# Projecting keys' and values' last 64 channels on separate array rows, and turning 32-bit units

### What is the reference?

```python
# x (2048 x 256), ctx (1601 x 192), Wkv (192 x 1024), 8 heads of 64 channels
x = layernorm(x)
x = x / max(x); x = (x - mean) * rsqrt(var + eps) * g_norm
q = x @ Wq
k, v = split(ctx @ Wkv)                 # by heads
k, v = [null_k, k], [null_v, v]         # 1602 keys
q = q / max(norm(q), 1e-12) * q_scale
k = k / max(norm(k), 1e-12) * k_scale
attn = softmax(q @ k.T * 8, masked)     # then attn @ v, @ Wo, layernorm, gate, residual, experts
```

### Which lines change?

- The last 64 channels of a context tile are copied beside themselves by GpSimd (`double_rest`), so that after turning they lie on partitions 0 to 63 and 64 to 127. The weights of keys for these channels lie on partitions 0 to 63, those of values on 64 to 127. Keys' and values' matmuls on them follow each other.
- The null key enters by one matmul of one row in the last tile, the null value by a DMA into `v`.
- Key projections rotate over three PSUM places; values have one. The copy of keys to SBUF is gone: units are read from PSUM. ScalarE copies values first, then squares.
- Units stay in 32 bits and are turned in 32 bits three steps after their projection. The two 16-bit halves are made from the turned result. The keys' channel scale is applied there, one factor for each partition (`scale_col`), and no longer on GpSimd for each tile.
- Sums of squares are taken a step later than before; the statistics of x are spread over 9 steps instead of 8, and centring of x begins a step later.
- `Wkv` is loaded by ScalarE's queue.

```diff
@@ GpSimd
+            def double_rest(i):
+                first = CTX_PARTS[i]
+                end = CTX_PARTS[i + 1] if i + 1 < len(CTX_PARTS) else KT
+                pool.wait_ge(in_ctx[i] if first < KT - 1 else in_ctx_tail, 16)
+                pool.tensor_copy(ctx_sb[:, first:end, CC:C], ctx_sb[:, first:end, P:CC]).then_inc(ctx_doubled, 1)
...
-                if n < KT:
-                    link(pool.tensor_tensor(inv_norm[b][:, :], norm_sq[b][:, :], minus_half[:, 0:H], ALU.pow))
-                    pool.tensor_tensor(row_scale[b], inv_norm[b][:, :].unsqueeze(2).to_broadcast([P, H, D]),
-                                       scale_qk[:, :].unsqueeze(1).to_broadcast([P, H, D]), ALU.mult
-                                       ).then_inc(scale_ready, 1)
...
+                pool.tensor_tensor(inv_norm[b][:, :], norm_sq[b][:, :], minus_half[:, 0:H], ALU.pow
+                                   ).then_inc(scale_ready, 1)
                 if n == 0:
+                    double_rest(2)
+                    double_rest(3)
                     later_constants()
-                if n == 1 + NT // 2:
+                if n == STATS_STEPS - 1:
                     x_deviations()
@@ ScalarE
+                if n < KT:
+                    act.activation(v[:, n, :], v_projection, ACT.Copy).then_inc(v_kept, 1)
                 act.activation(squares[n % 2], projection(n), ACT.Square).then_inc(squared, 1)
...
+            def high_half(n):
+                act.wait_ge(unit_turned, n + 1)
...
+                act.activation(turned_to(n, HIGH), turned_unit(n), ACT.Copy if n >= KT else ACT.Identity,
+                               scale=1.0 if n >= KT else scale_col[:, 0:1]).then_inc(high_kept, 1)
...
             for s in range(NU + 4):
+                if s >= 4:
+                    high_half(s - 4)
+                if 0 <= s - (KT - 2) < NT:
+                    centre_x(s - (KT - 2))
                 if s < NU:
                     square(s)
-                if 2 <= s < NU + 2:
-                    high_halves(s - 2)
-                if s >= 4:
-                    keep_turned(s - 4)
-                if 0 <= s - (KT - 3) < NT:
-                    centre_x(s - (KT - 3))
@@ TensorE
+                if 3 <= n < KT + 3:
+                    pe.wait_ge(unit_ready, n - 2)
                 if n < KT:
-                    if n >= 2:
-                        pe.wait_ge(kv_kept, n - 1)
-                    for half in range(2):
-                        cols = slice(half * INNER, (half + 1) * INNER)
-                        pe.matmul(pairbank[b][:, cols], chunk1T[b], wkv1[:, cols], start=True, stop=False)
-                        last = pe.matmul(pairbank[b][:, cols], chunk2T[b][0:C2 + 1, :], wkv2[0:C2 + 1, cols],
-                                         start=False, stop=True)
+                    outs = (projection(n), v_projection)
+                    for half, out in enumerate(outs):
+                        if half == 1 and n >= 1:
+                            pe.wait_ge(v_kept, n)
+                        pe.matmul(out, chunk1T[b], wkv1[:, half * INNER:(half + 1) * INNER], start=True, stop=False)
+                    for half, out in enumerate(outs):
+                        channels = slice(half * C2, (half + 1) * C2)
+                        last = pe.matmul(out, chunk2T[b][channels, :], wkv2[channels, :], start=False,
+                                         stop=(half == 1 or n < KT - 1))
...
-            def turn_halves(n):
...
+            def turn_unit(n):
+                pe.wait_ge(unit_ready, n + 1)
...
+                for pair in range(PAIRS):
+                    last = pe.transpose(turned_unit(n)[:, pair, :], unit[n % NH][:, pair * P:(pair + 1) * P], ident[:, :])
...
-                if s >= 4:
-                    turn_halves(s - 4)
+                if s >= 3:
+                    turn_unit(s - 3)
@@ VectorE
-                if n < KT:
-                    dve.tensor_copy(chunk1T[b], bank[b][:, 0:P])
-                    last = dve.tensor_copy(chunk2T[b][0:C2, :], bank[b][0:C2, P:2 * P])
...
+                dve.tensor_copy(turnedT[b], bank[b][:, 0:C]).then_inc(turnT_ready, 1)
...
+            def low_half(n):
+                dve.wait_ge(high_kept, n + 1)
                 if n < KT:
...
+                    ins = dve.scalar_tensor_tensor(turned_to(n, LOW), turned_unit(n), scale_col[:, 0:1],
+                                                   turned_to(n, HIGH), ALU.mult, ALU.subtract)
                 else:
...
+                    ins = dve.tensor_tensor(turned_to(n, LOW), turned_unit(n), turned_to(n, HIGH), ALU.subtract)
...
             for s in range(NU + 4):
                 if s + 1 < NU:
                     copy_turned(s + 1)
+                if 1 <= s <= NU:
+                    sum_squares(s - 1)
                 if 2 <= s < NU + 2:
                     units(s - 2)
-                if s < NU:
-                    sum_squares(s)
-                if 3 <= s < NU + 3:
-                    low_halves(s - 3)
-                if s - 4 >= KT:
-                    keep_turned(s - 4)
+                if s >= 4:
+                    low_half(s - 4)
...
-                if 1 <= s < 1 + NT // 2:
-                    token_stats(2 * s - 2)
-                    token_stats(2 * s - 1)
-                if s == 1 + NT // 2:
+                if 1 <= s <= STATS_STEPS:
+                    for t in range((s - 1) * NT // STATS_STEPS, s * NT // STATS_STEPS):
+                        token_stats(t)
+                if s == STATS_STEPS:
                     token_variances()
```

More of the change, by code:

```diff
@@ L58, in flamingo_block @@
     NU = KT + NT
+    STATS_STEPS = KT - 4
     assert D == 64 and C == 2 * P and P < CC < 2 * P and H * 2 * D == 1024 and QB == 4 * P
@@ L123, in flamingo_block @@
         wkv1 = part(2 * INNER)
-        wkv2 = part(2 * INNER)
+        wkv2 = part(INNER)
         qflat = q_later[:, :, :, :].rearrange("p a b c -> p (a b c)").bitcast(F32)
@@ L133, in flamingo_block, with turned_to @@
         x3 = [part(C) for _ in range(3)]
-        keys = [part(INNER) for _ in range(2)]
-        unit = [part(INNER) for _ in range(2)]
+        NH = 3
+        unit = [part(INNER) for _ in range(NH)]
         squares = [part(INNER) for _ in range(2)]
-        row_scale = [part(INNER).rearrange("p (h d) -> p h d", h=H) for _ in range(2)]
-        NH = 3
-        halves = [part(H * D).bitcast(F16).rearrange("p (o n) -> p o n", o=2) for _ in range(NH)]
         HIGH, LOW = 0, 1
-        def queries_of(t, half):
+        def turned_to(n, half):
+            if n < KT:
+                return kT[:, :, half, n * P:(n + 1) * P]
+            t = n - KT
             block = q_now[:, :, :] if t < TQ else q_later[:, t // TQ - 1, :, :]
@@ L173, in flamingo_block @@
         scale_qk = sb("scale_qk", [P, D])
+        scale_pair = sb("scale_pair", [P, 2 * D])
+        scale_col = sb("scale_col", [P, 1])
+        null_row = sb("null_row", [1, INNER])
+        null_place = sb("null_place", [1, P])
         scale_max = sb("scale_max", [P, 1])
@@ L236, in flamingo_block @@
         in_ctx = [sem(f"in_ctx{i}") for i in range(len(CTX_PARTS) - 1)]
-        in_ctx_tail, in_wkv1, in_wkv2, in_nullk, in_nullv = (
-            sem(n) for n in ("in_ctx_tail", "in_wkv1", "in_wkv2", "in_nullk", "in_nullv"))
+        in_ctx_tail, in_wkv1, in_wkv2k, in_wkv2v, in_nullk, in_nullv = (
+            sem(n) for n in ("in_ctx_tail", "in_wkv1", "in_wkv2k", "in_wkv2v", "in_nullk", "in_nullv"))
         in_wq, in_gnorm, in_qs, in_ks, in_mask1, in_mask2 = (
@@ L250, in flamingo_block @@
                              "wq_scaled", "wg_scaled", "wgT_kept"))
-        turned, turnT_ready, projected, squared, kv_kept, norm_ready, scale_ready, unit_ready = (
-            sem(n) for n in ("turned", "turnT_ready", "projected", "squared", "kv_kept", "norm_ready",
+        turned, turnT_ready, projected, squared, v_kept, norm_ready, scale_ready, unit_ready = (
+            sem(n) for n in ("turned", "turnT_ready", "projected", "squared", "v_kept", "norm_ready",
                              "scale_ready", "unit_ready"))
-        hi_ready, lo_ready, turned16, kept16a, kept16b = (
-            sem(n) for n in ("hi_ready", "lo_ready", "turned16", "kept16a", "kept16b"))
+        ctx_doubled = sem("ctx_doubled")
+        unit_turned, high_kept, low_kept = (sem(n) for n in ("unit_turned", "high_kept", "low_kept"))
         x_stats, x_rstd, x_factor, x3_ready = (sem(n) for n in ("x_stats", "x_rstd", "x_factor", "x3_ready"))
@@ L294, in projection @@
         def projection(n):
-            if n < KT:
-                return pairbank[n % 2][:, 0:INNER]
-            half = (n - KT) % 2
-            return pairbank[(n - KT) // 2 % 2][:, half * INNER:(half + 1) * INNER]
+            at = (n + 2) % 3 if n < KT else (n - KT) % 4
+            return pairbank[at // 2][:, at % 2 * INNER:(at % 2 + 1) * INNER]
+        v_projection = pairbank[1][:, INNER:2 * INNER]
         def norm_step(pair):
```

(123 more changed lines are left out.)

26 lines of the change are left out of this document (5 added, 21 removed).

### What does the profiler show before the change?

How to read it: one execution, slowest core, us unless ns; L and a number is a source line. 1 busy time by engine, 2 the same in 40 slices (tenths; PEclk the granted TensorE clock), 3 DMA queues, 4 the chain that set the end, 5 groups by cost and what they waited for, 6 DMA issues and landing times.

```text
span 643.9 us, 10816 instructions
## 1 busy us (share of the span) xinstructions
PE 599.6 (93%) x3471; PEld 282.3 (44%) x3472; DVE 469.2 (73%) x736; ACT 386.8 (60%) x532; POOL 178.7 (28%) x196
## 2 busy tenths in 40 slices
PE   5999999999999999999999999999999944899996
PEld 3454454333333432342443243252243422799995
DVE  1798899868888769879868888967987864233332
ACT  1477988866666466766556766637666211466662
POOL 0888998000000034103007102006201122022232
PEclk9999999999999999999999999999999955999999
DMA  8700000000000000004100002200000998433330
GB/s 220 263 2 0 2 1 1 3 16 17 1 17 17 2 17 17 1 19 153 59 16 16 0 16 82 65 0 0 0 0 31 355 348 312 110 106 102 84 87 22
DMA packets 25416, 41.54 MB, mean 65 GB/s; under 512 B 3077, under 2 KB 11494, under 8 KB 25256
## 3 DMA queue, kind: packets, MB, share of 16 engines
q1 hardware_dynamic: 21646, 34.60, 16.6%
q0 software_dynamic: 2384, 6.31, 2.7%
q10 hardware_dynamic: 1354, 0.23, 0.2%
HBM read 20.89 MB, written 18.02 MB: 60 GB/s over the span
## 4 chain that ended last, share of the span: by engine, by line
PE 72%; DVE 12%; POOL 6%; issue 4%; ACT 3%; DMA 2%; DVEq 0%; SPq 0%; POOLq 0%; ACTq 0%
PE bank L794 22%; PE pairbank L780 16%; PE bank L982 6%; PE pairbank L991 6%; PE bank L812 3%; DVE region L1191 3%; DVE region L1196 3%; PE pairbank L726 3%; PE pairbank L727 3%; POOL region L500 3%; POOL rows L503 2%; PE pairbank L736 2%; PE pairbank L737 2%; ACT region L591 2%; PE bank L752 2%
## 5 line engine op out<-in xcount | busy, mean ns | idle before, releaser
L591 ACT ACTIVATE region<-pairbank,key_bias,sim_scale 128x1024 f32<-128x1024 f32 (+1 forms) x208 | 241.5, 1201 | 136.8 <-PE pairbank L780 121.0
L1191 DVE TENSOR_TENSOR region<-region 128x1024 f32<-128x1024 f32 (+1 forms) x176 | 219.9, 1250 | 35.4 <-ACT region L591 29.3
L794 PE MATMUL bank<-region,v 128*64 128x512 f32 (+1 forms) x832 | 201.9, 605 | 0.2
L780 PE MATMUL pairbank<-q_now,kT 64*128 64x512 f16 (+1 forms) x1248 | 154.8, 378 | 4.6 <-ACT region L591 4.3
L780 PEld LDWEIGHTS pairbank<-q_now,kT 64*128 64x128 f16 (+1 forms) x1248 | 51.9, 95 | 126.2 <-ACT region L591 60.0
L794 PEld LDWEIGHTS bank<-region,v 128*64 128x64 f32 (+1 forms) x832 | 50.3, 136 | 103.2 <-issue 99.9
L496 POOL TENSOR_TENSOR st_w<-st_w,minus_half 128x4 f32<-128x4 f32 x4 | 4.1, 1033 | 204.8 <-DVE st_w L1231 204.8
L1196 DVE RECIPROCAL region<-bank 128x512 f32<-128x512 f32 x15 | 50.3, 3350 | 0.0
L515 POOL DMA_INDIRECT tokens_by_expert<-rows,slot_i x16 | 17.4, 1091 | 104.3 <-DVE rows L1294 70.6
L982 PE MATMUL bank<-region 128*128 128x128 f32 x368 | 45.0, 275 | 1.2 <-DVE region L1413 0.6
L982 PEld LDWEIGHTS bank<-region 128*128 128x128 f32 x368 | 44.5, 192 | 2.7 <-issue 1.6
(11 more groups left out here) (215 smaller groups left out, 717.6 us busy)
## 6 DMA issues: line engine op xcount, KB each, us to landing
tokens_by_expert<-empty_rows SPq DMA_DIRECT2D x8, 1285.0 KB, 15.4
region<-tokens_by_expert SPq DMA_DIRECT2D x23, 257.0 KB, 2.7
q_now<-q_later SPq DMA_DIRECT2D x12, 256.0 KB, 2.2
rows<-in_x SPq DMA_DIRECT2D x4, 512.0 KB, 9.5
w_first<-in_L_ffn_W SPq DMA_DIRECT2D x1, 2048.0 KB, 13.0
q_later<-in_L_ffn_W SPq DMA_DIRECT2D x1, 2048.0 KB, 8.2
kT<-in_L_ffn_W SPq DMA_DIRECT2D x2, 1024.0 KB, 13.9
q_later<-in_L_ffn_W SPq DMA_DIRECT2D x1, 1024.0 KB, 5.0
```

The lines of the kernel that those rows point to most:

```text
L591: act.activation(probs[k % NP][0:r, :], pairbank[k % 2][0:r, :], ACT.Exp, bias=key_bias[0:r, kt:kt + 1], scale=sim_scale[0:r, :]).then_inc ...
L780: last = pe.matmul(pairbank[k % 2][0:r, i * QB:(i + 1) * QB], kT[channels, pair, of_key, kt * P:kt * P + r], q_now[channels, 2 * pair + of ...
L794: last = pe.matmul(bank[pair % 2][i * D:(i + 1) * D, :], v[0:r, kt, h * D:(h + 1) * D], probs[k % NP][0:r, i * QB:(i + 1) * QB], start=(kt ...
L1191: dve.tensor_tensor(acc[0:r, :], acc[0:r, :], probs[k % NP][0:r, :], ALU.add).then_inc(psum_added, 1)
```

### What were the times without the change?

| | |
|---|---|
| median of three runs | 649.56 us (646.88 to 652.24) |
| the profiled execution, its span | 646.05 us, 643.9 us |
| TensorE, VectorE, ScalarE, GpSimd busy | 93%, 73%, 60%, 28% of the span |
| in 30 to 50 us (keys): TensorE, VectorE, ScalarE, GpSimd busy | 20.00, 17.88, 14.33, 18.00 us |
| in 80 to 100 us (queries): the same | 19.93, 19.75, 17.72, 18.46 us |
| a query tile in the chain that ended last | 2.4 to 2.5 us: four matmul instructions (1.72), eight turned halves (0.51 to 0.58), two turned inputs (0.23) |
| six score matmuls on 64 rows each, 512 columns, 16 bits, in the chain | 0.76 us |
| weights `Wkv`, issued at 1.28 us | first projection at 11.06 us |

### What did the forecast say?

TensorE was taken to bound the key stage, with VectorE close behind and becoming the limit. Gains of 3.5 us (keys), 1 us (queries), 1 us (before attention) and 0.5 us (weights) summed to 6 us: 643.5 us, between 638.5 and 648.5 us.

### What happened to the run time?

The edit saved 1.5% of the run time.

| | before | after |
|---|---|---|
| median, runs of the first comparison | 649.08 us (646.88 to 652.24) | 638.51 us (637.33 to 639.62) |
| ratio of the times | | 0.9851, 95% interval 0.9824 to 0.9878 |
| TensorE, VectorE, ScalarE, GpSimd busy in the whole span | 599.6, 469.2, 386.8, 178.7 us | 593.0, 460.5, 359.3, 155.4 us |
| 30 to 50 us (keys): the same four | 20.00, 17.88, 14.33, 18.00 us | 20.00, 19.77, 8.83, 10.51 us |

What follows compares the result with a forecast made beforehand.

Steps and rivals of the forecast that it cites:

- the two matmuls side by side: Key stage: two 64-channel projections on different array rows replace two of four projections, freeing 0.43 to 0.86 us per tile.
- TensorE would then need 3.3 to 3.7 us per key tile.: Key stage: TensorE's need per tile falls from 4.11 us, up to 11 us less over 13 tiles.
- the four 32-bit transposes: Key tile on TensorE: four transposes at 0.11 us cost what the eight halves did, 0.45 us.
- VectorE ... becomes the limit.: Key stage: VectorE keeps three 512-column operations, copy and token statistics, some 3.3 us per tile, and sets the limit.
- Tile 4 still starts near 28.7 us, behind constants on GpSimd and key biases on VectorE.: Key stage: tile 4's start stays near 28.7 us; VectorE's work is added from there.
- The first query projection then starts at 65 us.: End of the key stage: first query projection at 65 us instead of 68.48 us, a gain of 3.5 us.
- the wait of 3 us around the power of the x statistics: Key stage, after tile 4's start: a 3 us wait around the 3.36 us power, which stays.
- the variances: VectorE's work between tile 4's start and the first query projection: 4 us for variances.
- the scaling: VectorE's work between tile 4's start and the first query projection: 2 us for scaling.
- Queries: Query tiles: keep TensorE's pace of 2.46 us, perhaps 0.06 us less each, 1 us over 16 tiles.
- Before attention and at the start: Turning a step earlier gives 1 us before attention; the weights' earlier issue gives 0.5 us.
- The way to the other side: GpSimd's power and clamp enter the cycle, 0.2 us more over 29 steps, no pair overlap: 654 us; slower by over 1%: 0.07.

### Why was the prediction near, and its gain too small?

I forecast 643.5 us, a gain of 6 us; measured were 638.51 us against 649.08 us, 10.6 us. The direction held, and so did the source of the gain, the two matmuls side by side; the sum was too small. The median lies 0.01 us inside the lower end of the range (638.5 us), so that it lies inside at all is luck.

**The main cause.** The keys' and the values' last 64 channels are multiplied side by side on the two halves of TensorE's rows. The two matmuls took 1.06 us; with both put on rows 0 to 63 and all else as in the changed kernel they took 1.91 us, a key tile 4.44 us instead of 3.59 us, and the kernel 647.06 us instead of 638.51 us: 8.5 of the 10.6 us. Everything of the change but the side-by-side rows thus brought nothing that shows (ratio to before 0.9987, 0.9957 to 1.0016). The pair put alone into the kernel before (with other data for the values' last channels, and without the null key and value) brought 4.3 us (ratio 0.9928, 0.9901 to 0.9955). The shares don't add up, because the other parts make room for the pair: taking the sums of squares a step later brought nothing alone (ratio 0.9996), and putting them back in the changed kernel cost 4.4 us.

**"TensorE would then need 3.3 to 3.7 us per key tile."** Right: 3.59 us. The pair freed 0.66 us of a tile's 1.72 us for these channels. A tile became only 0.52 us shorter, because the four 32-bit transposes did not cost what the eight did here: behind the pair they took 0.59 us of the chain instead of 0.45 us.

**"VectorE ... becomes the limit."** This was to keep most of the pair's gain from showing, and it is wrong for the key tiles, though the 3.5 us that VectorE is at work in a tile are near the 3.3 us forecast. With 0.57 us of maxima taken off VectorE a tile still took 3.59 us. TensorE has the last word, and only just.

**"Tile 4 still starts near 28.7 us, behind constants on GpSimd and key biases on VectorE."** This is the step that cost most: it started at 24.92 us, 3.8 us earlier. I took the two works named as fixed in time. In VectorE's timeline of the kernel before, the key biases started 1 us later than the constants allowed:

```profile
24.25 0.69 DVE L1109 TENSOR_REDUCE norm_sq<-region 128x8 f32<-128x512 f32 x1 [1.24 <-ACT region L554]
24.85 0.14 DVE L1052 TENSOR_SCALAR sim_scale<-scale_max 128x1 f32<-128x1 f32 x1
24.91 0.14 DVE L1053 TENSOR_SCALAR shift<-scale_max 128x1 f32<-128x1 f32 x1
25.09 0.19 DVE L1056 COPY b1t<-bank 128x32 f32<-128x32 f32 x1
```

The constants had been written by 23.86 us. VectorE, in program order, was waiting 1.24 us for the square of tile 2, which waited for TensorE's projection of tile 2. In the changed kernel, in the same view, nothing of tile 2 stands ahead of them:

```profile
18.57 0.14 DVE L1051 TENSOR_SCALAR sim_scale<-scale_max 128x1 f32<-128x1 f32 x1
18.63 0.14 DVE L1052 TENSOR_SCALAR shift<-scale_max 128x1 f32<-128x1 f32 x1
20.76 0.19 DVE L1055 COPY b1t<-bank 128x32 f32<-128x32 f32 x1 [1.99 <-issue]
```

Now they wait for the constants, which end at 20.66 us, 3.2 us earlier. GpSimd's clamp of tile 0's norms, which stands ahead of the constants, starts 2.3 us earlier (14.91 us instead of 17.24 us), as the first projection starts 1.5 us earlier and is shorter. The row scale that also stood ahead of them (1.04 us) is gone, against 0.6 us for the doubled channels. Each variant tried moves tile 4: 25.79 us with the pair alone, 27.29 us with the sums a step later alone, 26.53 us with everything but the side-by-side rows.

**"The first query projection then starts at 65 us."** It started at 60.05 us. I had added VectorE's work to tile 4's start. Of the 5 us missed, 3.8 us are tile 4's start; from there I had counted 36.3 us and 35.1 us were needed. That these two are near is luck: my terms give 36.3 us only without the wait of 3 us around the power of the x statistics, which I named and left out of the sum; with it they give 39.3 us, a start at 68 us and almost no gain in the key stage. The trace has the wait, VectorE standing 1.23 and 0.77 us for GpSimd, and the projections of tiles 11 and 12 starting 0.5 and 1.0 us after TensorE could. The power itself took 2.93 us, not 3.36 us. Other terms were too large: the variances took 2.0 us (46.77 to 48.77 us) instead of 4 us and the scaling 0.8 us instead of 2 us.

**Queries.** Forecast 1 us, measured 2.3 us: 37.1 us from the first query projection to the end of the last instead of 39.4 us. The first three tiles took 0.8 us less, and from then on a tile took 2.37 us instead of 2.50 us on average (2.45 to 2.62 us), some 1.5 us together. The turning did not become cheaper: from start to start the eight 16-bit halves took 0.44 us too. What went is a pause of 0.06 to 0.23 us ahead of them, which the chain counts with them as 0.51 to 0.61 us. With the sums a step later alone a query tile took 2.43 us on average, so the order of the work on VectorE has a share in it; what the turning in 32 bits adds by itself no run shows.

**Before attention and at the start.** Turning a step earlier was to give 1 us ahead of attention; from the end of the last query projection to attention's first steps 0.3 us came. The weights' earlier issue was to give 0.5 us; with the weights put back on SyncE's queue tile 4 and attention's first steps came 0.7 us later, and no difference shows in the total (639.48 us instead of 638.51 us).

**The way to the other side.** With the sum and GpSimd's power in the cycle and no overlap of the 64-row pair, I reckoned 654 us. The pair did overlap, 1.06 us instead of 1.91 us, and sum and power stayed out of the cycle: in the key tiles GpSimd waits 1.59 us per tile for the sum,

```profile
40.63 0.24 POOL L478 TENSOR_SCALAR norm_sq<-norm_sq 128x8 f32<-128x8 f32 x1 [1.59 <-DVE norm_sq L1101]
40.96 1.67 POOL L481 TENSOR_TENSOR inv_norm<-norm_sq,minus_half 128x8 f32<-128x8 f32 x1
44.22 0.24 POOL L478 TENSOR_SCALAR norm_sq<-norm_sq 128x8 f32<-128x8 f32 x1 [1.59 <-DVE norm_sq L1101]
```

and the unit that needs the power starts at 44.05 us, 1.4 us after the power's end at 42.63 us. In the whole first stage VectorE waited for the power only twice, 0.77 us behind that of the x statistics and 0.39 us once in the query tiles. The worry was sound for a kernel that keeps the row scale: with the sums a step later alone, GpSimd became the path, and nothing was gained (648.69 us, ratio 0.9996).

### What carries over to other kernels?

Two matmuls of 64 rows that write different banks belong next to each other on different halves of the rows; that is worth almost one of them, if the other engines' order lets TensorE use it. In a software pipeline over engines in program order, look for an instruction that waits in its own tile's step (here a sum that waits for the square of the same tile): while TensorE is slow it costs nothing, and once TensorE is quick it takes part of the gain (4.4 us here). A start that seems pinned by fixed work should be checked for what stood ahead of that work on its engine.

### What did the runs show of the hardware?

- A 32-bit matmul of 64 rows and 512 columns is two instructions, and all four of a pair start within 0.5 us (37.6 to 38.1 us). They come at 1.06 us for the pair, not 0.86 us, and two in a row on the same rows at 1.91 us, not 1.72 us. The four transposes behind them take 0.59 us in the chain, and 0.44 us behind a 128-row projection; behind two matmuls on the same 64 rows they take 0.59 us as well. The Trainium skill, TensorEngine Tiling (Array Packing), Key Properties, says that changing the tiling mode drains TensorE; these 0.15 us agree with that, though no run here separates the switch from the rest.
- In the kernel before, GpSimd's clamp of 128 x 8 values took 0.57 us on average in the query tiles (80 to 105 us) and 0.24 us after the change (62 to 95 us):

```profile
L470 POOL TENSOR_SCALAR norm_sq<-norm_sq 128x8 f32<-128x8 f32 x11 | 6.3, 573 | 1.1 <-DVE norm_sq L1109 0.7
```

```profile
L478 POOL TENSOR_SCALAR norm_sq<-norm_sq 128x8 f32<-128x8 f32 x14 | 3.4, 240 | 4.4 <-DVE norm_sq L1101 4.2
```

  With the pair alone the power that began at 39.77 us, together with a VectorE operation on two SBUF inputs (to 40.43 us), took 2.21 us instead of 1.67 us, 0.54 us more. With the sums a step later alone the clamp that began at 43.06 us, while two such operations ran on VectorE (42.90 to 44.17 us), took 1.21 us; in that kernel's query tiles (80 to 105 us), where the two no longer meet in this way, the clamp took 0.24 us on average. The changed kernel's units and low halves read one of their inputs from PSUM, and both of GpSimd's operations keep their short times, but for one power of 1.92 us at 54.61 us. The Trainium skill, SBUF — State Buffer, Who interferes with whom, says that a VectorE instruction with two SBUF inputs contends with a GpSimd instruction that reads SBUF; these rows agree, and no run here tested it by itself.
